# Decay rows, spread matrices, the residual's bias and the prefix state moved in the order of a macaron attention kernel

## The edit

The copy of the decay rows' exponentials goes ahead of the copies of the own keys and the prefix tokens; the spread matrices 1, 2 and 3 are each made earlier in ScalarE's order; the prefix keys are scaled before v_t is copied; the bias of the residual leaves its place ahead of the last token's mix and goes behind the third batch's product on GpSimd; TensorE makes the prefix state ahead of the head sums in batch 4; the second feed-forward's h_hi is cast ahead of its root and h_lo ahead of its reciprocal; the raw block has 16 spare columns instead of 8.

```diff
-        raw_all = sb("raw_all", [P, RAW * WIDE * K + 8])
+        raw_all = sb("raw_all", [P, RAW * WIDE * K + 16])
...
-            pool.wait_ge(x_moved, 32)
-            nc.gpsimd.tensor_tensor(x_own, x_own, ln_b, ALU.add).then_inc(x_biased, 1)
-
             pool.wait_ge(ha_first, 1)
             pool.wait_ge(xm_done, K)
...
                 if b == 1:
                     add_prefix(1, "v")
+                if b == 2:
+
+                    pool.wait_ge(x_moved, 32)
+                    nc.gpsimd.tensor_tensor(x_own, x_own, ln_b, ALU.add).then_inc(x_biased, 1)
...
             nc.scalar.copy(v_hi[:, :, 1:P], by_k(half(U[0], 0))[:, :, 0:P - 1]).then_inc(v_hi_done, 1)
+            decay_rows()
             act.wait_ge(k_mm, 1)
             nc.scalar.copy(ks[:, :, 1:P], by_k(half(U[1], 0))[:, :, 0:P - 1]).then_inc(k_out, 1)
             act.wait_ge(h_turned, 4)
             nc.scalar.copy(ha[:, :, 0::SEQ], by_k(half(T[1], 0))[:, :, 1::P - 2]).then_inc(ha_first, 1)
             nc.scalar.copy(ha[:, :, 1:P], by_k(half(T[1], 0))[:, :, 0:P - 1]).then_inc(ha_pre, 1)
-            decay_rows()
+            spread_matrices(1)
             act.wait_ge(r_mm, 1)
...
             nc.scalar.copy(r_t[:, :, P - 1:P], Y[1][:, 2 * C - K:].unsqueeze(2)).then_inc(r_out, 1)
+            act.wait_ge(xx_pre_done, 1)
+            scale_prefix("k")
             act.wait_ge(v_lo_done, 1)
             nc.scalar.copy(v_t[:, :, 0:P - 1], by_k(half(U[0], 0))[:, :, 0:P - 1]).then_inc(v_out, 1)
-            act.wait_ge(xx_pre_done, 1)
-            scale_prefix("k")
-            spread_matrices(1)
             scale_prefix("v")
+            spread_matrices(2)
             token_powers()
...
-            spread_matrices(2)
             act.wait_ge(r_out, 2)
...
             channel_powers()
+            spread_matrices(3)
             act.wait_ge(vpre_mm, 1)
             nc.scalar.copy(v_pre, half(U[1], 0)).then_inc(vpre_out, 1)
-            spread_matrices(3)
             load_table(3, ACT.Silu)
...
             norm_root(N_O)
+            h_high(True)
             norm_root(N_F2)
-            h_high(True)
             load_table(5, ACT.Silu)
...
             norm_stats(N_F2, h[:, 1, :])
+            h_low(True)
             norm_rstd(N_F2)
...
-            h_low(True)
...
             for b in range(BATCHES):
                 if b + 2 < BATCHES:
                     spread_v(b + 2)
+                if b == 4:
+                    prefix_state()
                 if b and b % 2 == 0:
                     sum_heads(b // 2 - 1)
...
-                if b == 4:
-                    prefix_state()
```

## What the kernel has to compute

```python
x = x + 0.5 * ffn(layernorm(x))                # 16 experts, top 6, and a shared one
xn = layernorm(x)
xx = concatenate([xn[:, 1:2], xn[:, :-1]], 1) - xn
r, k, v = ((xn + xx * tm_m) @ Wm.T for m in "rkv")
g = sigmoid((xn + xx * tm_g) @ Wg.T)
w = exp(-exp(time_decay))
for t in range(T):                             # per head, D = 16
    kv = k[t][:, None] * v[t][None, :]
    o[t] = r[t] @ (S + u[:, None] * kv)
    S = w[:, None] * S + kv
y = (o * g) @ Wo.T
x = x + layernorm(y) * ln_w + ln_b
x = x + 0.5 * ffn(layernorm(x))
```

## Where the time went without the edit

| | before |
|---|---|
| median of 3 runs | 133.56 us (133.5 to 133.79) |
| the profiled execution's own time | 133.55 us |
| its span on the slowest core (core 3) | 131.8 us; the eight cores 129.9 to 131.8 |
| PE busy in the span | 121.3 us, 92% |
| DVE busy | 84.6 us, 64% |
| ACT busy | 68.0 us, 52% |
| POOL busy | 45.3 us, 34% |
| TensorE's granted clock, core 3, 70 to 76 and 76 to 82 us | 0.98 and 0.74 of full |
| the same, 82 to 88 us | 1.00 |

### Profiler output for the unedited kernel

How to read it: one execution, slowest core, us unless ns; L and a number is a source line. 1 busy time by engine, 2 the same in 40 slices (tenths; PEclk the granted TensorE clock), 3 DMA queues, 4 the chain that set the end, 5 groups by cost and what they waited for, 6 DMA issues and landing times.

```text
span 131.8 us, 2408 instructions; the slowest of 8 cores (129.9 to 131.8 us)
## 1 busy us (share of the span) xinstructions
PE 121.3 (92%) x874; PEld 111.4 (85%) x874; DVE 84.6 (64%) x172; ACT 68.0 (52%) x134; POOL 45.3 (34%) x57
## 2 busy tenths in 40 slices
PE   5989999999999999999988399995899999999992
PEld 5979899999999999998886396982698888988991
DVE  0676899869677777687795269539656774430441
ACT  3646971775863556456585591699008223132320
POOL 4040000590542453239932728925400041232100
PEclk9999999999999999999999959999999999999999
DMA  4999997985685368800000000000000000000001
GB/s 101 199 269 271 324 250 224 249 264 147 152 271 209 85 158 214 343 0 0 10 22 12 2 0 5 0 0 0 0 2 0 5 0 0 0 0 5 2 0 40
DMA packets 4492, 12.64 MB, mean 96 GB/s; under 512 B 641, under 2 KB 1408, under 8 KB 4352
## 3 DMA queue, kind: packets, MB, share of 16 engines
q1 hardware_dynamic: 4192, 12.32, 32.0%
q10 hardware_dynamic: 288, 0.16, 0.5%
HBM read 12.22 MB, written 0.13 MB: 94 GB/s over the span
## 4 chain that ended last, share of the span: by engine, by line
PE 65%; DMA 8%; POOL 8%; issue 6%; DVE 6%; ACT 4%; SPq 1%; DVEq 0%; POOLq 0%; ACTq 0%
DMA raw_all<-in_w 8%; PE Y L1195 6%; PE Y L1196 6%; PE Y L1197 6%; PE G L1260 5%; PE U L1260 4%; PE U L1195 4%; PE U L1196 4%; PE U L1197 4%; PE G L1197 3%; PE G L1196 3%; PE G L1195 3%; PE U L1264 2%; PE G L1264 2%; PE T L1276 2%
## 5 line engine op out<-in xcount | busy, mean ns | idle before, releaser
L460 POOL TENSOR_TENSOR sil<-sil,cb 128x512 f32<-128x512 f32 (+1 forms) x11 | 16.2, 1473 | 34.9 <-ACT sil L611 20.9
L848 DVE TENSOR_TENSOR w_lo<-raw_all,w_hi 128x1024 fp32r<-128x1024 f32 (+2 forms) x21 | 22.9, 1102 | 0.3 <-ACT w_hi L603 0.3
L603 ACT CAST w_hi<-raw_all 128x1024 fp32r<-128x1024 f32 (+2 forms) x20 | 19.1, 973 | 2.4 <-DMA raw_all<-in_w 2.3
L1195 PE MATMUL Y<-w_hi,turned_sb 128*128 128x256 f32 x69 | 20.2, 293 | 0.1
L1196 PE MATMUL Y<-w_hi,turned_sb 128*128 128x256 f32 x69 | 19.4, 281 | 0.0
L1197 PE MATMUL Y<-w_lo,turned_sb 128*128 128x256 f32 x69 | 19.4, 281 | 0.0
L625 ACT CAST turned_sb<-T 128x512 fp32r<-128x512 f32 (+2 forms) x19 | 10.4, 546 | 11.6 <-PE T L1276 8.4
L869 DVE TENSOR_TENSOR T<-sil,U 128x512 f32<-128x512 f32 (+1 forms) x14 | 8.9, 636 | 9.1 <-POOL sil L460 9.0
L1195 PE MATMUL U<-h_hi,w_hi 128*128 128x256 f32 x50 | 14.3, 287 | 0.2 <-DVE w_lo L848 0.2
L460 POOL TENSOR_TENSOR sil<-sil,comb 128x512 f32<-128x512 f32 (+1 forms) x5 | 5.4, 1072 | 26.4 <-ACT sil L614 26.4
L611 ACT ACTIVATE sil<-G 128x512 f32<-128x512 f32 (+1 forms) x14 | 7.8, 557 | 12.8 <-PE G L1197 12.7
(11 more groups left out here) (218 smaller groups left out, 294.1 us busy)
## 6 DMA issues: line engine op xcount, KB each, us to landing
raw_all<-in_w SPq DMA_DIRECT2D x15, 512.0 KB, 5.4
raw_all<-in_w SPq DMA_DIRECT2D x3, 384.0 KB, 6.9
aw<-in_aw SPq DMA_DIRECT2D x1, 1024.0 KB, 8.4
raw_all<-in_w SPq DMA_DIRECT2D x3, 256.0 KB, 3.7
cst<-in_consts SPq DMA_DIRECT2D x1, 508.0 KB, 6.3
aw<-in_aw SPq DMA_DIRECT2D x1, 256.0 KB, 5.4
x<-in_x ACTq DMA_DIRECT2D x1, 128.0 KB, 3.0
x<-in_x SPq DMA_DIRECT2D x1, 128.0 KB, 2.8
```

The lines of the kernel that those rows point to most:

```text
L460: nc.gpsimd.tensor_tensor(by, by, weight, ALU.mult).then_inc(scaled_done, 1)
L603: nc.scalar.copy(piece(w_hi, i), raw[:, i % RAW, 0:n]).then_inc(hi_done, 1)
L848: nc.vector.tensor_tensor(piece(w_lo, i), raw[:, i % RAW, 0:n], piece(w_hi, i).bitcast(F32), ALU.subtract).then_inc(lo_done, 1)
L1195: nc.tensor.matmul(out, m_h, w_h, start=first, stop=False)
```

## Timing with the edit

Run time went down by 3.1%.

| | before | after |
|---|---|---|
| median | 133.53 us (133.24 to 133.79, 4 runs) | 129.44 us (128.56 to 129.93, 4 runs) |
| ratio, with its 95% interval | | 0.9687 (0.9629 to 0.9746) |
| profiled execution: own time, span | 133.55, 131.8 us | 129.93, 128.1 us |

A forecast was written before the change was run, and what follows sets the result against it. It took the attention stage as a relay of waits, with VectorE and TensorE not full. The sum was 133.56 - 2.4 - 0.57 - 0.15 + 0.4 = 130.84; it predicted 130.9 us, range 130.0 to 132.2.

The forecast's parts named there:

- the relay's path: Attention stage: GpSimd's bias waits for moved rows, delaying mix, last-token product, ScalarE's second spread matrix; VectorE idles 3.44 us.
- the 2.4: Attention stage: the third batch is spread about 2.4 us sooner; prefix values and gate projection should move with it.
- the 0.4: Set against the gains: TensorE's clock, 0.74 of full from 76 to 82 us, may fall on the gate projection; 0.4 us.
- the last-token product: End of TensorE's order ahead of the third batch's spread: put at 1.02 us, ending near 73.2 us.
- The own projection of r: TensorE in the attention stage: about 0.4 us later, as its bank is copied after the decay rows.
- Prefix state ahead of the head sums: TensorE, 86.39 to 86.96 us: the swap takes 0.57 us from VectorE's 3.46 us wait for the prefix state.
- h_hi ahead of the root: In front of the last feed-forward stage: h_hi cast before the 0.29 us root saves about 0.15 us.
- The bias: GpSimd, attention stage: it waits until 71.52 us for moved rows and holds the mix; moved, it falls into a gap.
- The longer raw block: Part of the strongest way to a loss: it slows accesses behind it; with half-speed gate projection, 133.9 us; slower 0.04.

## Review

### Why the prediction was wrong

The prediction had the direction and the relay's path right, but forecast a gain of 2.7 us where 4.1 were measured. It summed three gains (2.4, 0.57 and 0.15 us) and set 0.4 us against them. Two terms of that sum failed: the 2.4, which was 3.1, and the 0.4, for which there was no net loss.

**The main cause, and the term that was mis-sized.** The cause of the 4.1 us is the order of the attention's relay, and above all that the third batch is spread 3.1 us sooner. With idle TensorE products put into both kernels, so that neither loses its clock on more than a core or two and neither chain is held up, they took 133.02 and 128.89 us, and the way from the own tokens' residual to the last feed-forward is 36.2 to 36.3 us on every core in the one and 32.2 to 32.3 in the other. The prediction said that the third batch's spread would come 2.4 us sooner, because the last-token product would end near 73.2 us, 10.3 us behind the residual's add. The spread started 9.6 us behind the add. Two numbers were put too high, as these rows show, first of core 3 before (residual's add at 62.93 us) and then of core 5 after (62.49):

```profile
69.30 0.37 ACT L721 COPY raw_all<-U 128x254 f32<-128x254 f32 x1 [0.59 <-PE U L1327]
...
70.21 1.13 PE L1327 MATMUL T<-raw_all,aw 128*128 128x127 f32 x8
...
70.89 0.70 DVE L1089 TENSOR_TENSOR G<-raw_all,G 128x512 f32<-128x512 f32 x1 [1.40 <-ACT decay_t L640]
```

```profile
68.16 0.91 ACT L641 ACTIVATE decay_t<-decay_t,lam_neg 128x254 f32<-128x254 f32 x2
...
69.81 1.13 PE L1328 MATMUL T<-raw_all,aw 128*128 128x127 f32 x8
...
70.00 0.69 DVE L1090 TENSOR_TENSOR G<-raw_all,G 128x512 f32<-128x512 f32 x1 [0.95 <-PE G L1385]
...
71.26 0.95 PE L1338 MATMUL Y<-last_mix,aw 128*128 128x1 f32 x8
...
72.06 0.36 PE L1384 MATMUL T<-v_hi,spread_sb 128*128 128x256 f32 x1
```

The own projection of r was put 0.4 us later, because its bank is copied after the decay rows now, but it starts 7.32 us behind the add, where it was 7.28: ScalarE had a free stretch of 0.59 us before the keys' copy, most of the decay rows' 0.91 us went into it, and the keys' copy itself starts only 0.11 us later. And the last-token product was charged with the 1.02 us of its row, though the spread starts 0.80 us behind the start of that product; the next product starts before the end that the row shows. Together these are 0.6 us of the missing 0.7.

The prediction counted the decay rows' move only as a cost. It is a gain too: VectorE's first product waited for these rows before (L640 above) and started 7.96 us behind the add; after, it starts at 7.51. By this VectorE is free when the third batch is spread. As an estimate, it would else have taken that batch up 0.17 us later (0.45 us less the 0.28 that it waits now).

**The clock, step by step.** The prediction set 0.4 us against the change, since the clock, which was 0.74 of full between 76 and 82 us, might fall on a more costly place. That place exists: in the profiled execution three of the changed kernel's eight cores drop to the lower level at the first prefix projection, and it costs them 1.3 to 1.5 us (33.58 to 33.69 against 32.24 us of the same way). But five cores keep the clock, where before all eight lost it.

What the clock costs each kernel is shown by the short fillings. Averaged over the eight cores, the way with the fillings is 0.5 us shorter than without them in the kernel before (36.76 and 36.27) and 0.5 in the changed one (32.76 and 32.26). In time, the filling took the kernel before from 133.96 to 133.02 us; it took the changed kernel to 128.89, from 129.44 in another job, which is 0.6 us by the times and 0.9 by the ratios to the kernel before (0.9687 and 0.9620). So the clock costs about 0.9 us before and 0.6 to 0.9 after; the two nearly cancel, and the gain is 4.1 us with the clock in play and with it all but taken out. The first of these two gains rests on four executions from 128.56 to 129.93 us (its ratio of 0.9687 has the interval 0.9629 to 0.9746), the second is the firmer. There was no net loss to set against the gain: the prediction counted what the clock may cost after the change, and not what it had cost before. The Trainium skill's page "TensorE: Matmul & The Clock Gate" (Part 1: The HAM clock gate) says that the gate opens or closes by how busy TensorE has lately been and that the result varies from run to run. The traces agree that it varies: in one execution the same program, after the same 1.23 us of waiting, ran at 1.2 GHz on core 5 and at 2.4 GHz on core 0.

**Prefix state ahead of the head sums.** Forecast 0.57 us, measured 0.66 (the prefix state follows the gate projection's start by 4.05 us in place of 4.71). The size is about right.

**h_hi ahead of the root.** Forecast 0.15 us, measured 0.17 (4.58 us from the gated sums to the last feed-forward in place of 4.75). The size is about right. Neither of these two was timed by itself; both are read from the pair of filled kernels.

**The bias.** The forecast that it was GpSimd's wait for the moved rows that held the last token's mix was right, but it is not the whole of the gain. With the bias alone put back in the changed kernel it took 132.55 us, where the kernel before took 133.88 beside it and the changed kernel had taken 129.44. The spread then came 1.4 us later in the relay but still 1.7 sooner than in the kernel before, since the spread matrix was ready ahead of ScalarE's copy of the last token; and all eight cores lost the clock again. On the cores at clock 0.987 the way from the residual to the last feed-forward was 1.4 to 1.5 us longer than on the changed kernel's cores at the same clock, as much as the spread was late; on the others it was 1.9 to 2.7 us longer. So about half of the 2.7 to 3.1 us is the relay and the rest goes with the clock; this is read from the traces, and no run held the clock in that kernel. How the other 1.7 us of the spread divide among the moves on ScalarE was not measured.

**The longer raw block.** It was kept as a way to a loss. Alone it changed nothing: 133.80 against 133.88 us, ratio 0.9985 (0.9967 to 1.0003).

The sum with the measured terms is 3.1 + 0.66 + 0.11 (between the prefix state and the gated sums) + 0.17 = 4.04 us, against 4.13 between the two filled kernels and 4.09 between the two as they are.

### What to carry to other kernels

When a wait is taken out of a relay of engines, place every queue's instructions again by start to start, not by the length of a row, and look for free stretches that an earlier instruction may fall into: here these two readings made 0.6 us of a gain of 3.1. Where the granted clock falls in a stage with holes, fill each hole with idle products that are shorter than the hole, in both versions, and compare those. This takes the clock out of the comparison. A filling longer than its hole holds up the chain: in the kernel before the long one cost more than the clock (0.6% slower, where the short one was 0.7% faster), and in the changed kernel it gave 129.37 us where the short one gave 128.89.

### What the runs showed of the hardware

- The loss of the clock is not a property of the program alone. In one execution of the changed kernel cores 2, 3 and 5 lost it at the first prefix projection and the others did not, and a core pays 1.3 to 1.5 us for it. The four runs of the changed kernel range from 128.56, in which no core was under 0.998, to 129.93, in which three were at 0.987; the two others had one core each at 0.987 and took 129.24 and 129.65.
- A move inside SBUF by one partition, 127 rows of 1 KB, is slow. The DMA view of the kernel before, from 60 to 75 us in 40 slices of 0.375 us (tenths busy, GB/s), with its line on the queue:

```profile
DMA  0000000100000000000000000000000000000000
GB/s 0 0 0 0 0 0 0 44 0 0 0 0 5 14 22 11 11 19 26 23 25 25 25 25 25 25 22 25 25 0 0 0 0 0 0 0 0 22 0 0
...
q1 hardware_dynamic: 160, 0.13, 2.8%
```

It was issued at 63.38 us, and the bytes flow from 64.5 to 70.9 us, at about 25 GB/s from 66.8 on; GpSimd's bias, which waits for these rows and for one more that was issued at 65.52, began at 71.52. The engines' share stays under a tenth, but it is a mean over 16 DMA engines and doesn't show that they had room: the queue's packets took 2.8% of 16 engines' 15 us, which is 6.7 us, about the 6.4 us in which the bytes flowed. So the rows went about one after another and not side by side. In this kernel, whatever needs such rows is best placed 8 us behind their issue.
